# Layer one of a two-layer graph network: 512-column sums, a row in one operation, and words, bytes and stores in another order

## The chip, the cores and the metric

The kernel runs on one core of one Trainium2 chip. The metric is the device time of one execution, in microseconds (us); the time before is the median of three runs. A span is the time from the first to the last instruction of one profiled execution.

Names: TensorE (PE in the profile; PEld its weight loads), VectorE (DVE), ScalarE (ACT), GpSimd (POOL), SyncE (SP), which issues nearly all transfers.

## The reference

`x` is 4096 x 256, `adj` a 4096 x 4096 matrix of zeros and ones. Two layers follow each other, each with a residual and a layer norm. What matters of the reference:

```python
deg = jnp.maximum((adj != 0).astype(jnp.float32).sum(-1), 1.0)
# layer one
a_norm = dinv * (adjacency + eye) * dinv            # dinv = rsqrt(deg)
h0 = relu((a_norm @ x + x) @ W + b)
x = layernorm(x + h0)
# layer two
scores = s_left[:, None] + s_right[None, :]
e = where(adj_a != 0, exp(-leaky_relu(scores, 0.01)), 0.0)
x_a = (e / (sum(e, axis=1) + 1e-05)) @ (x @ W_sa)
x_b = adj_b @ (x @ W_gcnb) + b_gcnb
x = layernorm(x + sigmoid(attn_a * x_a + attn_b * x_b))   # attn: sigmoids of dots with Wa, Wb
```

## The kernel before

**Numbers in two parts.** A matmul's operand in fp32r has fewer digits than fp32, so a value is kept as a high part (rounded to fp32r) and a low part (the rest), and both are summed. `X` holds x @ W0 in this form: 32 tiles of 128 rows, in each 256 columns of high and 256 of low parts.

**Prologue** (to 38.8 us). TensorE transposes x and multiplies it by W0; ScalarE takes the high parts (`z_high`), VectorE the low parts (`z_low`).

**Layer one**, 32 tiles of 128 rows, m = 0 to 31. For each tile:

1. SP loads its 128 rows of `adj` in four quarters of 1024 columns (`raw_quarter`, line 356, 512 KB each). There are four buffers, one for each quarter; a quarter's load waits until ScalarE has converted that quarter of the tile before.
2. ScalarE turns a quarter into bytes and sums it for the degree (`to_bytes`, line 681). The quarter 0 waits until GpSimd's `degrees` of the tile before the last is done.
3. TensorE transposes the bytes, four to a 32-bit word, in two halves h of four transposes (`turn`, line 1272); ScalarE copies each half out of PSUM into `adjw`, which layer two reads again (`copy_words`, line 687).
4. VectorE turns the words into fp32r zeros and ones in four units of 1024 columns (`to_float`, line 924, into `af0`). A unit's buffer is free when TensorE has used it for the tile before.
5. TensorE sums the rows (`sum_unit`, line 1284): 4 units x 8 blocks of 128 x (high, low), 64 matmuls of 256 columns into one half of a PSUM bank.
6. VectorE's `combined` scales the sum by 1/degree and adds the own term `pre` (made by GpSimd in `own_z`), the bias, ReLU and x (lines 936, 940); `moments` takes mean and variance; GpSimd raises the variance to the power -1/2 (`norm_scale`, lines 558 and 560); VectorE's `normed` normalises the row, adds a shift (a 15th of one of its columns, so that the column can carry a one), and splits it into high and low parts in `x1p` (lines 966 to 975). Four dots with vectors `VB` (line 955) give the terms of layer two. GpSimd's `fix` writes the ones, and SP stores the row in `x1_dram` (`tile_out`) and loads the next x (`tile_in`).

TensorE's turn for tile m is written ahead of its sums for tile m - 1, and the other engines work on m, m - 1 and m - 2 at once. Each engine runs its own list in the order of the code, and waits on semaphores. `there(m)` is false for tiles outside 0 to 31; `after` waits if the value is positive; `past` has no meaning here.

In tiles 6 and 10 of its list SP spills one chunk of `adjw` (2 MB) to DRAM, since only six of the eight chunks fit.

**Layer two**: 8 blocks of 512 columns, 32 steps each. In a step ScalarE makes `af` (line 768) and the exponentials (line 772), VectorE multiplies and clips them to `em` (line 1040), ScalarE and GpSimd split `em` into `ehi` and `elo` (lines 781, 612), and TensorE does ten matmuls of 512 columns (lines 1379 to 1399). VectorE finishes tiles 30 and 31 among its first steps. Steps need the left terms `slB0`, which SP reads back from DRAM, and the rows `xs`.

**The end.** After the last step the sums are multiplied by the weights (line 1452), in eight products; the bias is added by a matmul of one row in fp32 (line 1459), and VectorE, ScalarE and GpSimd finish four tiles in a chain of small operations (`logits4` to `normed4`).

## Time and profile before

| | us |
|---|---|
| median of 3 runs (lowest 961.89, highest 963.09) | 963.02 |
| profiled execution, its own time | 956.34 |
| span of the profiled execution | 954.5 |
| busy: TensorE matmul / weight load | 944.2 / 838.7 |
| busy: VectorE / ScalarE / GpSimd | 691.5 / 667.6 / 571.0 |
| prologue, layer one, layer two with the end | 38.8, 272.7, 643.0 |

The stages are read from TensorE's timeline: the first turn of tile 1 at 38.76, the first matmul of layer two at 311.47. TensorE's granted clock is 0.997 of full speed over the span. Matmuls are pipelined and their ends are modelled, so the pace of TensorE is read from the starts of matmuls, not from the length of one.

### The profile page before, as it was taken

To read this page: it belongs to the slowest core of one execution; us is meant where nothing else is said; L and a number is where in the kernel's file an instruction comes from. 1 tells how busy PE (TensorE), PEld (TensorE's weight loads), DVE (VectorE), ACT (ScalarE), POOL (GpSimd) and SP (SyncE) were. 2 spreads that over 40 slices of the span, in tenths; PEclk is the share of its full clock that TensorE was granted. 3 is DMA by queue.
4 is the path that set the end of the run, shared out by engine and by line. 5 is a ranking of instruction groups with operands and counts; after the bars stand their busy time and mean duration, and the time that the engine had idled before them with its cause. 6 is when DMAs were issued, how large, how long until landed. Compare 5 with 4: busy or idle time off the path is not lost.

```text
span 954.5 us, 19791 instructions
## 1 busy us (share of the span) xinstructions
PE 944.2 (99%) x5554; PEld 838.7 (88%) x5554; DVE 691.5 (72%) x1387; ACT 667.6 (70%) x1233; POOL 571.0 (60%) x767
## 2 busy tenths in 40 slices
PE   9999999999999999999999999999999999999996
PEld 9999999999999788888888888888888888888885
DVE  5788888889888743577577667757757766875774
ACT  6876566666562787867867877777787786677773
POOL 0366667767775665565565555656565665665665
PEclk9999999999999999999999999999999999999998
DMA  9899998888884245434363433333343342434322
GB/s 319 242 314 375 365 330 285 288 288 300 295 285 141 67 160 186 189 139 154 117 231 112 140 123 115 143 108 142 113 146 118 108 161 99 154 104 148 121 93 72
DMA packets 54060, 176.42 MB, mean 185 GB/s; under 512 B 6370, under 2 KB 20482, under 8 KB 45186
## 3 DMA queue, kind: packets, MB, share of 16 engines
q1 hardware_dynamic: 54018, 175.94, 53.6%
q8 instruction: 16, 0.26, 0.1%
q14 instruction: 26, 0.21, 0.1%
HBM read 159.12 MB, written 16.79 MB: 184 GB/s over the span
## 4 chain that ended last, share of the span: by engine, by line
PE 97%; DVE 2%; ACT 0%; issue 0%; POOL 0%; POOLq 0%; DVEq 0%; ACTq 0%
PE bank L1284 25%; PE bank L1395 12%; PE bank L1399 12%; PE bank L1396 12%; PE bank L1380 12%; PE bank L1379 12%; PE bank L1413 4%; PE bank L1272 3%; PE bank L1326 2%; PE bank L1311 1%; PE bank L1258 0%; PE bank L1452 0%; DVE st L1224 0%; DVE w L1215 0%; PE bank L1429 0%
## 5 line engine op out<-in xcount | busy, mean ns | idle before, releaser
L612 POOL TENSOR_TENSOR elo<-em,ehi 128x512 fp32r<-128x512 f32 x256 | 338.6, 1323 | 249.4 <-ACT ehi L781 249.4
L1040 DVE SCALAR_TENSOR_TENSOR em<-bank,qsr,af 128x512 f32<-128x512 f32 x256 | 191.1, 749 | 180.6 <-ACT bank L772 175.8
L1284 PE MATMUL bank<-X,af 128*128 128x256 f32 x2048 | 253.1, 284 | 0.0
L1284 PEld LDWEIGHTS bank<-X,af 128*128 128x128 f32 x2048 | 247.4, 192 | 0.0
L768 ACT ACTIVATE af<-adjw 128x512 fp32r (+1 forms) x256 | 161.3, 630 | 100.3 <-PE bank L1380 89.6
L1395 PE MATMUL bank<-ehi,xs 128*128 128x512 f32 x512 | 199.5, 390 | 1.1 <-ACT ehi L781 1.1
L1379 PE MATMUL bank<-af,xs 128*128 128x512 f32 x512 | 199.8, 390 | 0.0
L1380 PE MATMUL bank<-af,xs 128*128 128x512 f32 x512 | 199.5, 390 | 0.0
L1396 PE MATMUL bank<-ehi,xs 128*128 128x512 f32 x512 | 199.4, 389 | 0.0
L772 ACT ACTIVATE bank<-slB,nsr 128x512 f32 (+1 forms) x256 | 173.1, 676 | 5.8 <-DVE em L1040 5.8
L781 ACT CAST ehi<-em 128x512 fp32r<-128x512 f32 x256 | 155.3, 607 | 6.7 <-DVE em L1040 6.7
L1399 PE MATMUL bank<-elo,xs 128*128 128x512 f32 x512 | 157.7, 389 | 0.0
L681 ACT ACTIVATE rowb<-raw 128x1024 uint8<-128x1024 f32 x128 | 134.7, 1055 | 21.4 <-DMA raw<-in_adj_dram 14.9
L1395 PEld LDWEIGHTS bank<-ehi,xs 128*128 128x128 f32 x512 | 96.1, 188 | 22.0 <-ACT ehi L781 1.6
L1399 PEld LDWEIGHTS bank<-elo,xs 128*128 128x128 f32 x512 | 96.0, 188 | 20.5 <-POOL elo L612 0.4
L1396 PEld LDWEIGHTS bank<-ehi,xs 128*128 128x128 f32 x512 | 96.1, 188 | 20.3
L1379 PEld LDWEIGHTS bank<-af,xs 128*128 128x128 f32 x512 | 96.1, 188 | 19.9 <-DVE otA_lo L1050 1.1
L1380 PEld LDWEIGHTS bank<-af,xs 128*128 128x128 f32 x512 | 96.1, 188 | 18.5
L924 DVE TENSOR_SCALAR af<-adjw 128x1024 fp32r (+1 forms) x128 | 89.4, 698 | 22.7 <-PE bank L1284 16.8
L687 ACT COPY adjw<-bank 128x512 f32<-128x512 f32 (+1 forms) x64 | 37.0, 580 | 74.5 <-PE bank L1272 74.5
L955 DVE SCALAR_TENSOR_TENSOR bank<-u,VB 128x256 f32<-128x256 f32 x128 | 54.5, 445 | 0.0
L560 POOL TENSOR_TENSOR rstd<-vare,consts 128x1 f32<-128x1 f32 x60 | 44.1, 735 | 4.7
(145 smaller groups left out, 1061.9 us busy)
## 6 DMA issues: line engine op xcount, KB each, us to landing
raw<-in_adj_dram SPq DMA_DIRECT2D x128, 512.0 KB, 5.5
xs<-x_parts SPq DMA_DIRECT2D x64, 1024.0 KB, 4.9
x_parts<-x1p SPq DMA_DIRECT2D x32, 256.0 KB, 5.6
xe<-x_parts SPq DMA_DIRECT2D x32, 256.0 KB, 3.9
xres<-in_x_dram SPq DMA_DIRECT2D x32, 128.0 KB, 5.4
adj_spill<-adjw SPq DMA_DIRECT2D x2, 2048.0 KB, 10.6
adjw<-adj_spill SPq DMA_DIRECT2D x2, 2048.0 KB, 9.3
X_in<-in_x_dram SPq DMA_DIRECT2D x7, 512.0 KB, 10.0
```

Of the source, the lines that this page charges most:

```text
L612: pool.tensor_tensor(elo[:, k % EH_SLOTS, :], em[:, k % EM_SLOTS, :], ehi[:, k % EH_SLOTS, :].bitcast(F32), ALU.subtract).then_inc(s_elo, 1)
L681: act.activation(rowb[:, t % 2, q * QUARTER:(q + 1) * QUARTER], raw[:, q, :], ACT.Copy, bias=ZERO, accum_out=degq[:, t % 2, q:q + 1]).then ...
L768: act.activation(af[:, k % AF_SLOTS, :], chunk, ACT.Copy, bias=-ZERO).then_inc(s_af, 1)
L772: act.activation(e1x[0 if first else k % 2][:, :], sl, ACT.Exp, bias=nsr[:, T * PACK + b:T * PACK + b + 1], scale=SLOPE - 1.0).then_inc(s_ ...
L781: act.copy(ehi[:, (k - 1) % EH_SLOTS, :], em[:, (k - 1) % EM_SLOTS, :]).then_inc(s_ehi, 1)
L1040: dve.scalar_tensor_tensor(out=em[:, k % EM_SLOTS, :], in0=e1x[0 if first else k % 2][:, :], scalar=qsr[:, col:col + 1], in1=af[:, k % AF_ ...
L1284: ins = pe.matmul(bank[i][:, 0:D], af0[:, unit, j * P:(j + 1) * P], X[:, unit * JU + j, part * D:(part + 1) * D], start=(unit == 0 and j = ...
L1379: pe.matmul(accA[c][:, :], hi[c], a, start=(k == 0), stop=False, skip_group_check=True)
L1380: ins = pe.matmul(accA[c][:, :], lo[c], a, start=False, stop=(k == NT - 1), skip_group_check=True)
L1395: pe.matmul(accE[c][:, :], hi[c], eh, start=(k == 0), stop=False, skip_group_check=True)
L1396: pe.matmul(accE[c][:, :], lo[c], eh, start=False, stop=False, skip_group_check=True)
L1399: ins = pe.matmul(accE[c][:, :], hi[c], el, start=False, stop=(k == NT - 1), skip_group_check=True)
```

## The change

It has seven parts.

- *Sums.* A matmul takes the high and the low part of X together, 512 columns, into a whole PSUM bank: 32 matmuls for a tile. `combined` then adds the two halves of the bank in two operations. The four transposes of a half stand ahead of the units 0 and 2, no longer all eight ahead of the unit 0.
- *Rows in one operation.* GpSimd works out a row's shift with its scale (`norm_shift`), so that VectorE normalises and shifts in one operation (`row`). The four vectors `VB` are changed once, at the start, so that dots with a shifted row come out right (`fold_vectors`; ScalarE sums the vectors for it). ScalarE makes the high part (`row_high`), VectorE the low part and two of the dots a tile later (`row_end`), GpSimd's `fix` comes a tile later. `u` has two buffers.
- *Units.* The fourth unit of a tile's words is turned into floats by ScalarE (`last_unit`), no longer by VectorE.
- *Bytes.* ScalarE's tile now starts with a copy of words, and its byte conversions are those of the next tile.
- *Transfers.* A row's store and the next load of x stand between the third and the fourth quarter of raw; a spill of 2 MB is cut into four of 512 KB, one for each tile; the left terms `slB0` are loaded ahead of the first two `xs`.
- *Seam.* VectorE's first exponential product stands ahead of the row of tile 30.
- *End.* The bias is a matmul of two rows (high and low part) in fp32r; the exponentials and reciprocals of two tiles go together; residual sums of three tiles move to GpSimd; x for the last tiles is loaded ahead of a store.

TensorE at the end of the prologue and the first tile of layer one. `bank<-W0s` are the last products of the prologue, `rowb` holds the bytes, `af` the floats. Before:

```order
L1326 MATMUL bank<-W0s,xT_hi 128x256 x2
L1326 MATMUL bank<-W0s,xT_lo 128x256
L1272 MATMUL bank<-ident,rowb 128x128 x8
L1284 MATMUL bank<-X,af_75 128x256 x64
L1272 MATMUL bank<-ident,rowb 128x128 x8
```

After:

```order
L1433 MATMUL bank<-W0s,xT_hi 128x256 x2
L1433 MATMUL bank<-W0s,xT_lo 128x256
L1380 MATMUL bank<-ident,rowb 128x128 x4
L1394 MATMUL bank<-X,af_76 128x512 x16
L1380 MATMUL bank<-ident,rowb 128x128 x4
```

Half of a tile's transposes have moved behind half of its sums, and 32 matmuls of 256 columns have become 16 of 512.

ScalarE, one tile in the middle of layer one, from the copy of the first half of the words (`adjw<-bank2`) on. `rowb<-raw` are the byte conversions. Before:

```order
L687 COPY adjw_49<-bank2 128x4x128
L681 ACTIVATE rowb_74,degq_53<-raw_73 128x1024 x2
L687 COPY adjw_49<-bank3 128x4x128
L681 ACTIVATE rowb_74,degq_53<-raw_73 128x1024 x2
L687 COPY adjw_49<-bank2 128x4x128
```

After:

```order
L741 COPY adjw_49<-bank2 128x4x128
L735 ACTIVATE rowb_75,degq_53<-raw_74 128x1024 x2
L767 ACTIVATE af0_76<-adjw_49 128x1024
L741 COPY adjw_49<-bank3 128x4x128
L735 ACTIVATE rowb_75,degq_53<-raw_74 128x1024
L754 CAST x1p_84<-u_83 128x256
L735 ACTIVATE rowb_75,degq_53<-raw_74 128x1024
```

The fourth unit (`af<-adjw`) has come in ahead of the second copy, and the high part of a row (`x1p<-u`) ahead of the last byte conversion.

GpSimd, one tile of layer one, from the degrees or the own term on. `vare` and `rstd` are the variance and its power -1/2, `row_sb` the shift, `xones` and `x1p` the fix, `pre` the own term. Before:

```order
L553 TENSOR_TENSOR rdeg<-rdeg,consts 128x1
L558 TENSOR_TENSOR vare<-mv,consts 128x1
L560 TENSOR_TENSOR rstd<-vare,consts 128x1
L571 TENSOR_TENSOR pre<-X 128x256
L575 TENSOR_SCALAR pre<-pre,rdeg 128x256
L578 TENSOR_TENSOR pre<-pre,b0B 128x256
L585 TENSOR_TENSOR xones<-x1p 128x1
L588 TENSOR_TENSOR x1p<-consts 128x2
```

After:

```order
L596 TENSOR_TENSOR pre<-pre,b0B 128x256
L602 TENSOR_SCALAR row_sb<-mv,u 128x1
L576 TENSOR_TENSOR vare<-mv,consts 128x1
L578 TENSOR_TENSOR rstd<-vare,consts 128x1
L608 TENSOR_SCALAR row_sb<-row_sb,rstd 128x1
L616 TENSOR_TENSOR xones<-x1p 128x1
L619 TENSOR_TENSOR x1p<-consts 128x2
L566 TENSOR_TENSOR degs<-degq 128x2
```

Two operations have come in around the power, the one behind it needs its result, and the fix has moved ahead of the degrees.

VectorE at the seam of the layers, from the moments of tile 30 on; `em` are the exponential products. Before:

```order
L946 BN_STATS stats<-u 128x6
L949 BN_AGGR mv<-stats 128x2
L966 TENSOR_SCALAR u<-u,mv,rstd 128x256
L970 TENSOR_SCALAR row_sb<-u 128x1
L972 TENSOR_SCALAR x1p<-u,row_sb 128x256
L955 SCALAR_TENSOR_TENSOR bank,dots<-u,VB 128x256
L975 SCALAR_TENSOR_TENSOR x1p<-u,row_sb,x1p 128x256
L955 SCALAR_TENSOR_TENSOR bank,dots<-u,VB 128x256 x3
L1040 SCALAR_TENSOR_TENSOR em<-bank,qsr,af 128x512 x2
L936 SCALAR_TENSOR_TENSOR u<-bank,rdeg,pre 128x256
L940 SCALAR_TENSOR_TENSOR u<-u,xres 128x256
L1040 SCALAR_TENSOR_TENSOR em<-bank,qsr,af 128x512 x3
```

After:

```order
L1033 BN_STATS stats<-u 128x6
L1036 BN_AGGR mv<-stats 128x2
L1068 TENSOR_TENSOR x1p<-u,x1p 128x256
L1046 SCALAR_TENSOR_TENSOR bank,dots<-u,VB 128x256 x2
L1148 SCALAR_TENSOR_TENSOR em<-bank,qsr,af 128x512
L1056 TENSOR_SCALAR u<-u,rstd,row_sb 128x256
L1046 SCALAR_TENSOR_TENSOR bank,dots<-u,VB 128x256 x2
L1020 SCALAR_TENSOR_TENSOR u<-bank,rdeg,pre 128x256
L1023 SCALAR_TENSOR_TENSOR u<-bank,rdeg,u 128x256
L1027 SCALAR_TENSOR_TENSOR u<-u,xres 128x256
L1148 SCALAR_TENSOR_TENSOR em<-bank,qsr,af 128x512 x2
```

The first product has moved ahead of the row of tile 30, and the combining of tile 31 ahead of the second product.

The diff, cut to its core:

```diff
+MEAN = -16.0
...
-            def spill(k):
+            def spill(k, piece):
                 sp.wait_ge(s_word, 2 * TPB * (k + 1))
-                sp.dma_start(spill_dram[k], adjw[:, slot_of(k), :, :].rearrange("p a n -> p (a n)"))\
+                groups = slice(piece * NG // PIECES, (piece + 1) * NG // PIECES)
+                words = slice(piece * NG // PIECES * CHUNK, (piece + 1) * NG // PIECES * CHUNK)
+                sp.dma_start(spill_dram[k][:, words], adjw[:, slot_of(k), groups, :].rearrange("p a n -> p (a n)"))\
                     .then_inc(s_spill, 16)
 
             def stream(m, t):
                 if there(m):
-                    raw_in(m, t)
+                    for q in range(3):
+                        raw_quarter(m, t, q)
                 if there(m - 5):
                     tile_out(m - 5, (t - 5) % TPB)
                 if there(m - 1):
                     tile_in(m - 1, (t - 1) % 4)
+                if there(m):
+                    raw_quarter(m, t, 3)
                 for k in range(SPILL):
-                    if isinstance(m, int) and m == TPB * (k + 1) + 2:
-                        spill(k)
+                    for piece in range(PIECES):
+                        if isinstance(m, int) and m == TPB * (k + 1) + 2 + piece:
+                            spill(k, piece)
...
-            sp.wait_ge(s_conv, 4 * NT)
-            xs_in(0, 0)
             sp.wait_ge(s_turn, 2 * NT)
             sp.wait_ge(s_slout, 16)
             sp.dma_start(slB0[:, :], sl_rows(0, TPB)).then_inc(s_slB[0], 16)
+            sp.wait_ge(s_conv, 4 * NT)
+            xs_in(0, 0)
...
+            def norm_shift(m, i):
+
+                pool.wait_ge(s_c0, TILE0 * m + AGGR0)
+                past(pool)
+                pool.tensor_scalar(shift[:, i:i + 1], mv[:, i, 0:1], MEAN, u[:, i, ONES:ONES + 1], ALU.mult, ALU.add)\
+                    .then_inc(s_shift, 1)
+                norm_scale(i, s_c0, TILE0 * m + AGGR0, s_rstd0, m)
+                pool.wait_ge(s_shift, 2 * m + 1)
+                pool.wait_ge(s_rstd0, 2 * m + 2)
+                past(pool)
+                pool.tensor_scalar(shift[:, i:i + 1], shift[:, i:i + 1], rstd[:, i:i + 1], SHIFT, ALU.mult, ALU.mult)\
...
             def tile(m, t):
+                if there(m - 2):
+                    norm_shift(m - 2, t % 2)
+                if there(m - 3):
+                    fix(m - 3, (t - 3) % 2)
                 if there(m):
                     degrees(m, t)
-                if there(m - 2):
-                    norm_scale(t % 2, s_c0, TILE0 * (m - 2) + AGGR0, s_rstd0, m - 2)
-                if there(m):
                     own_z(m, t)
-                if there(m - 2):
-                    fix(m - 2, t % 2)
...
+            def residual4(t):
+                pool.wait_ge(s_th4, t + 1)
+                pool.wait_ge(s_x4, t + 1)
+                pool.tensor_tensor(r4[:, t, :], w4[:, t, :], xe4[:, t, 0:D], ALU.add).then_inc(s_r4, 1)
...
+            def row_high(m, i):
+                act.wait_ge(s_c0, TILE0 * m + 4)
+                after(act, s_x1out[i], 8 * (m - i))
+                past(act)
+                act.copy(x1p[:, i, 0:D], u[:, i, :]).then_inc(s_x1h, 1)
...
+            def last_unit(m, slot, t):
+
+                act.wait_ge(s_word, 2 * m + 2)
+                after(act, s_mm, UNITS * m)
+                g, unit = JU // PACK, UNITS - 1
+                past(act)
+                act.activation(
+                    af0[:, unit, :].rearrange("p (g b i) -> p g b i", g=g, b=PACK),
+                    adjw[:, bass.ds(slot, 1), unit * g:(unit + 1) * g, t * P:(t + 1) * P].bitcast(U8)
+                    .rearrange("p a g (i b) -> p (a g) b i", b=PACK), ACT.Copy, bias=-ZERO).then_inc(s_af3, 1)
+
+            def tile(m, t, slot, before):
 
                 if there(m):
-                    to_bytes(m, t, 0)
-                    to_bytes(m, t, 1)
-                copy_words(m - 1, prev, (t - 1) % TPB, 0)
+                    copy_words(m, slot, t, 0)
+                if there(m + 1):
+                    to_bytes(m + 1, (t + 1) % TPB, 0)
+                    to_bytes(m + 1, (t + 1) % TPB, 1)
+                if there(m - 1):
+                    last_unit(m - 1, before, (t - 1) % TPB)
                 if there(m):
-                    to_bytes(m, t, 2)
-                    to_bytes(m, t, 3)
-                copy_words(m - 1, prev, (t - 1) % TPB, 1)
+                    copy_words(m, slot, t, 1)
+                if there(m + 1):
+                    to_bytes(m + 1, (t + 1) % TPB, 2)
+                if there(m - 2) and not (isinstance(m, int) and m == NT):
+                    row_high(m - 2, t % 2)
+                if there(m + 1):
+                    to_bytes(m + 1, (t + 1) % TPB, 3)
...
-                dve.scalar_tensor_tensor(out=ui, in0=sums[:, 0:D], scalar=rdeg[:, t, 0:1], in1=own,
-                                         op0=ALU.mult, op1=ALU.add).then_inc(s_pl, 2)
+                after(dve, s_dots, m - 1)
+                dve.scalar_tensor_tensor(out=ui, in0=sums[:, D:2 * D], scalar=rdeg[:, t, 0:1], in1=own,
+                                         op0=ALU.mult, op1=ALU.add).then_inc(s_pl, 1)
...
+            def row(m, t):
+
+                i, c = t % 2, m * TILE0
+                dve.wait_ge(s_shift, 2 * m + 2)
+                dve.tensor_scalar(u[:, i, :], u[:, i, :], rstd[:, i:i + 1], shift[:, i:i + 1], ALU.mult, ALU.add)\
+                    .then_inc(s_c0, 1)
...
             def normed(m, t):
-
-                i, c = t % 2, m * TILE0
-                ui = u[:, :]
-                dve.wait_ge(s_rstd0, 2 * m + 2)
-                dve.tensor_scalar(ui, ui, mv[:, i, 0:1], rstd[:, i:i + 1], ALU.subtract, ALU.mult)\
-                    .then_inc(s_c0, 1)
-                after(dve, s_x1out[i], 8 * (m - i))
-                dve.wait_ge(s_c0, c + 4)
-                dve.tensor_scalar(shift[:, i:i + 1], u[:, ONES:ONES + 1], SHIFT, None, ALU.mult).then_inc(s_shift, 1)
-                dve.wait_ge(s_shift, m + 1)
-                dve.tensor_scalar(x1p[:, i, 0:D], ui, shift[:, i:i + 1], None, ALU.add).then_inc(s_c0, 1)
+                row(m, t)
                 dot(m, t, 0)
-                dve.wait_ge(s_c0, c + 5)
-                dve.scalar_tensor_tensor(out=x1p[:, i, D:2 * D], in0=ui, scalar=shift[:, i:i + 1],
-                                         in1=x1p[:, i, 0:D].bitcast(F32), op0=ALU.add, op1=ALU.subtract)\
+                dot(m, t, 1)
+
+            def row_low(m, t):
+                i = t % 2
+                dve.wait_ge(s_x1h, m + 1)
+                dve.tensor_tensor(x1p[:, i, D:2 * D], u[:, i, :], x1p[:, i, 0:D].bitcast(F32), ALU.subtract)\
                     .then_inc(s_x1, 1)
-                dot(m, t, 1)
+
+            def fold_vectors():
+
+                dve.wait_ge(s_vsum, 4)
+                dve.scalar_tensor_tensor(out=vfold[:, 1, :], in0=VB[:, :, ONES], scalar=MEAN, in1=vfold[:, 0, :],
+                                         op0=ALU.mult, op1=ALU.add).then_inc(s_vfold, 1)
+                dve.wait_ge(s_vfold, 1)
+                dve.tensor_scalar(vfold[:, 0, :], vfold[:, 1, :], FOLD, None, ALU.mult).then_inc(s_vfold, 1)
+                dve.wait_ge(s_vfold, 2)
+                for v in range(4):
+                    dve.tensor_scalar(VB[:, v, :], VB[:, v, :], vfold[:, 0, v:v + 1], None, ALU.add)\
+                        .then_inc(s_vfold, 1)
+                dve.wait_ge(s_vfold, 6)
+                dve.memset(VB[:, :, ONES], 0.0).then_inc(s_vfold, 1)
+                dve.wait_ge(s_vfold, 7)
...
+            def row_end(m, t):
+                row_low(m, t)
+                dot(m, t, 2)
+                dot(m, t, 3)
 
             def tile(m, slot, t):
 
-                e = (t - 2) % TPB
                 if there(m - 2):
-                    combined(m - 2, e)
+                    combined(m - 2, (t - 2) % TPB)
+                    moments(m - 2, (t - 2) % TPB)
                 to_float(m, slot, t, 0)
-                if there(m - 2):
-                    moments(m - 2, e)
+                if there(m - 3):
+                    row_end(m - 3, (t - 3) % TPB)
                 to_float(m, slot, t, 1)
                 if there(m - 2):
-                    normed(m - 2, e)
+                    normed(m - 2, (t - 2) % TPB)
                 to_float(m, slot, t, 2)
-                if there(m - 2):
-                    dot(m - 2, e, 2)
-                    dot(m - 2, e, 3)
-                to_float(m, slot, t, 3)
...
                 for j in range(JU):
-                    for part in range(2):
-                        ins = pe.matmul(bank[i][:, 0:D], af0[:, unit, j * P:(j + 1) * P],
-                                        X[:, unit * JU + j, part * D:(part + 1) * D],
-                                        start=(unit == 0 and j == 0 and part == 0),
-                                        stop=(unit == UNITS - 1 and j == JU - 1 and part == 1))
+                    ins = pe.matmul(bank[i][:, :], af0[:, unit, j * P:(j + 1) * P], X[:, unit * JU + j, :],
+                                    start=(unit == 0 and j == 0), stop=(unit == UNITS - 1 and j == JU - 1))
                 ins.then_inc(s_mm, 1)
...
-                if there(m):
-                    for h in range(2):
-                        turn(m, i, h)
                 for unit in range(UNITS):
+                    if there(m) and unit % 2 == 0:
+                        turn(m, i, unit // 2)
                     sum_unit(m - 1, (i - 1) % 2, unit)
...
-                pe.matmul(qA_last[t][:, 0:D], ones4[0:1, :], bgB[0:1, :], start=False, stop=True,
+                pe.matmul(qA_last[t][:, 0:D], onesr[0:2, :], bias[0:2, :], start=False, stop=True,
                           skip_group_check=True).then_inc(s_qA4, 1)
```

## Rows read from the trace of the kernel before

**Rows 1.** Page, part 4: the last chain, shares of the span by engine.

```profile
PE 97%; DVE 2%; ACT 0%; issue 0%; POOL 0%; POOLq 0%; DVEq 0%; ACTq 0%
```

**Rows 2.** Timeline (start us, length us, engine, line, what): TensorE, layer one.

```profile
202.03 7.91 PE L1284 MATMUL bank<-X,af 128*128 128x256 f32 x64
209.78 1.04 PE L1272 MATMUL bank<-ident,rowb 128*128 128x128 f32 x8
210.57 7.92 PE L1284 MATMUL bank<-X,af 128*128 128x256 f32 x64
```

**Rows 3.** Timeline, TensorE, one step of layer two, ten matmuls.

```profile
500.99 0.39 PE L1379 MATMUL bank<-af,xs 128*128 128x512 f32 x1
...
503.25 0.28 PE L1413 MATMUL bank<-Wsa_sb_hi,otE_hi 128*128 128x258 f32 x1
```

**Rows 4.** Timeline, TensorE, four transposes of words in the prologue.

```profile
24.33 0.60 PE L1272 MATMUL bank<-ident,rowb 128*128 128x128 f32 x4
24.76 0.60 PE L1311 MATMUL bank<-ident,X_in 128*128 128x128 f32 x4
```

**Rows 5.** Timeline, ScalarE, layer one; in brackets the idle time before it.

```profile
210.51 0.59 ACT L687 COPY adjw<-bank 128x512 f32 x1 [3.29 <-PE bank L1272]
```

**Rows 6.** Groups by line and shape: count, busy us, mean ns, idle before.

```profile
L924 DVE TENSOR_SCALAR af<-adjw 128x1024 fp32r x80 | 55.4, 693 | 11.9 <-PE bank L1284 11.3
...
L768 ACT ACTIVATE af<-adjw 128x512 fp32r<-128x512 uint8 x64 | 40.3, 630 | 32.3 <-PE bank L1380 21.5 <-PE bank L1284 10.8
...
L936 DVE SCALAR_TENSOR_TENSOR u<-bank,rdeg,pre 128x256 f32<-128x256 f32 x32 | 15.1, 472 | 0.0
...
L551 POOL TENSOR_SCALAR degs<-degs 128x1 f32<-128x1 f32 x32 | 11.8, 369 | 6.5 <-POOL degs L549 6.5
L828 ACT ACTIVATE w<-w 128x256 f32<-128x256 f32 x28 | 11.7, 419 | 47.1 <-DVE w L1092 47.1
```

**Rows 7.** Windows: length, busy by engine (count), clock, DMA share, GB/s.

```profile
56.63:73.73 17.10, 17.10 (x148) 17.10 (x146) 15.06 (x41) 11.02 (x21) 11.66 (x26) 1.00 0.99 335
107.91:125.01 17.10, 17.10 (x148) 17.10 (x146) 14.72 (x40) 11.02 (x21) 11.09 (x25) 1.00 1.00 374
244.76:261.85 17.09, 17.09 (x147) 17.09 (x146) 15.15 (x41) 10.77 (x21) 13.11 (x26) 1.00 0.89 300
```

**Rows 8.** Waits, 160 to 300 us, GpSimd: us in total, times, longest.

```profile
POOL vare L558 <- DVE mv L949: 15.9, 17, 1.5
POOL xones L585 <- DVE x1p L975: 8.7, 16, 0.6
```

**Rows 9.** Timeline, GpSimd: the power in layer one, and at its end.

```profile
206.07 0.92 POOL L560 TENSOR_TENSOR rstd<-vare,consts 128x1 f32<-128x1 f32 x1
206.59 0.96 POOL L571 TENSOR_TENSOR pre<-X 128x256 f32 x1
...
308.21 0.55 POOL L560 TENSOR_TENSOR rstd<-vare,consts 128x1 f32<-128x1 f32 x1
```

**Rows 10.** Waits, 60 to 100 us, ScalarE.

```profile
ACT rowb L681 <- DMA raw<-in_adj_dram: 7.2, 5, 5.0
```

**Rows 11.** Line 356, loads of raw, 60 to 140 us: issue to landing.

```profile
DMA to landing us min/median/max: 3.5/5.6/12.2
```

**Rows 12.** Timeline, TensorE, the first two steps of layer two.

```profile
311.47 0.40 PE L1379 MATMUL bank<-af,xs 128*128 128x512 f32 x1
...
313.69 0.50 PE L1395 MATMUL bank<-ehi,xs 128*128 128x512 f32 x1 [1.12 <-ACT ehi L781]
...
315.64 0.40 PE L1379 MATMUL bank<-af,xs 128*128 128x512 f32 x1
```

**Rows 13.** Timeline, the last block's end, TensorE and VectorE.

```profile
938.47 0.69 PE L1459 MATMUL bank<-bgB,ones 1*128 1x256 f32 x2
939.09 0.39 PE L1452 MATMUL bank<-Wg_sb_hi,otA_hi 128*128 128x258 f32 x1
...
951.76 0.41 DVE L1250 TENSOR_SCALAR w<-r,mv,rs 128x256 f32<-128x256 f32 x1 [0.94 <-POOL rs L665]
```

191 lines of the change are left out of this document (118 added, 73 removed).

## The prediction

> **What bounds the kernel now.** I read the chain of work that ended last first: 97% of the span is TensorE, released by nothing but its own previous instruction [rows 1]. So only three kinds of change can count: fewer TensorE nanoseconds, a new wait on TensorE, and the places where TensorE already waits (the seam between the layers, the last block's end). The timeline of TensorE in the first layer is next [rows 2]: the reader sees a fixed beat. A tile's 64 matmuls of 256 columns start at 202.03 and end at 209.78, when the 8 transposes of the next tile start; the next tile's matmuls start at 210.57. That is 7.75 us of sums (121.1 ns each), 0.79 us of transposes, 8.54 us a tile, 32 tiles. Everything else in this layer has slack against that beat, and the question is what the slack becomes when the beat shortens.
>
> **The sums, 512 columns at once.** The before kernel loads the same 128x128 weights twice, for the high and the low half of X. After the change 32 matmuls of 512 columns do the work of 64. The first layer has none of that width, but the second has nothing else: ten in a step, and from the first of one step to the instruction behind the tenth it is 500.99 to 503.25, or 226 ns each [rows 3]. Same type, same weight size, same bank width, so I take 226 against 2 x 121.1 = 242 ns. A tile's sums become 32 x 0.226 = 7.23 us. The transposes are split into two groups of four; a group of four costs 0.43 us (24.33 to 24.76, [rows 4]), so 0.86 us where eight in a row cost 0.79. New beat: 7.23 + 0.86 = 8.09 us, 0.45 less. Over 31 tiles that is 14.0 us, and the last tile, which has no transposes, gives 7.75 - 7.23 = 0.5. Together **-14.5 us**, if TensorE stays the bound.
>
> Against this stands a rule. The Trainium skill (TensorE: Matmul & The Clock Gate, Back-to-back issue gap) gives N / 2.4 + 2.5 ns between matmuls when warm; by it two of 256 would be 218.3 ns and one of 512 would be 215.8, an estimate of 2.5 ns saved per pair and 2.6 us in the layer. The trace disagrees with both figures (242 and 226).
>
> **Who must keep up with 8.09 us.** *ScalarE* sits idle 3.29 us in each tile before it copies the words [rows 5], so 8.54 - 3.29 = 5.25 us are occupied. It gains the fourth byte-to-float conversion of a tile, 1024 wide; its 512-wide kin takes 0.63 us, so at most 1.26; and the high half of a row, 256 wide, at the 0.42 us of its 256-wide tanh [rows 6]. Sum 6.93: it keeps up, with 1.16 us over. *VectorE* is busy 15.15 us in the two tiles from 244.76, 7.58 a tile [rows 7]. It loses one conversion (0.69) and gains a second pass over PSUM for the low half (0.47, both [rows 6]); the row's four operations become two. At most 7.36: it keeps up. Three waits are added behind TensorE's back. ScalarE's high half waits for VectorE's row and for the store of the row two tiles earlier; behind it stands the tile's last byte conversion. VectorE's low half waits for that high half; behind it stand two dots and a conversion. SP's store waits for GpSimd's fix, now a tile later; behind it stand one load of x and the fourth quarter of raw. All three look back a whole tile or more, so I cost them nothing while GpSimd and the loads hold the beat; if that cover goes, the price is in the next two parts.
>
> *GpSimd* is the tight one. Of its 8.54 us it waits 15.9 / 17 = 0.94 for the moments and 8.7 / 16 = 0.54 for the low half [rows 8]: 7.06 occupied. It gains two 128x1 operations (0.37 each, [rows 6]), and the second must wait for the power that is now pipelined with the next operation: that one starts 0.52 after the power, while the power takes 0.92 [rows 9], so 0.40 more. Sum 7.06 + 0.74 + 0.40 = 8.20, over the beat by 0.11. Where VectorE leaves it alone the power takes 0.55 [rows 9]; with that the sum is 7.06 + 0.74 + 0.03 = 7.83. VectorE has less to do than before, so I take the middle, about 8.0. Being late is forgiven for a while: TensorE asks for ScalarE's conversion after 0.86 + 3 x 1.81 = 6.29 us of its tile. ScalarE has it after 0.43 (four transposes) + 0.59 (a copy, [rows 5]) + 2 x 1.02 (byte conversions, each a quarter of 5.25 less two copies) + 1.26 = 4.3: 2.0 us of cover. By the order the degrees that gate the byte conversions are some 1 us early (an estimate). So about 3 us of accumulated lateness cost nothing; at 8.20 it is 0.11 x 29 = 3.2. I add **0**.
>
> **The loads.** A tile reads four quarters of 512 KB, stores 256 KB and reads 128 KB: 2.49 MB, 308 GB/s at the new beat, against 374 seen [rows 7]. The eight tiles that also spill 512 KB need 3.01 MB, 372 GB/s: no reserve. The saturated stretches show 335 to 374 [rows 7]. At 335 such a tile takes 8.99 us, eight of them 7.2 us too long; at 374, nothing. In the middle, 355 GB/s, it is 0.4 x 8 = 3.2 us, of which the 2.0 us of cover above go off: **+1.2 us**, ends 0 and +7.2. In favour: before, ScalarE waited up to 5.0 us for raw [rows 10] when a whole 2 MB spill stood ahead of a quarter, and the beat did not move; now the spill goes out in quarters.
>
> **Start, seam, end.** Four sums of 256 columns on ScalarE (4 x 0.42 us) and as many on VectorE now lie before the first tile. TensorE needs their successor 6.29 us into that tile: **+0.3**, ends 0 and +2. At the seam, the first step of the second layer runs from 311.47 to 315.64, 4.17 us where a step costs 2.26, with 1.12 us waited for the first exponentials [rows 12]. VectorE used to finish a whole row before the first exponential product; now that product comes first, but a combine of the last tile still stands before the second. Of 1.9 us lost I take half back: **-0.9**, ends 0 and -1.9. The early load of the left terms is hidden either way: ScalarE's wait there was for TensorE. In the last block's end the bias is a matmul of one row in fp32, 938.47 to 939.09 or 0.62 us [rows 13], four times; as fp32r it should cost a 256-column matmul, 0.12: 2.0 us off TensorE. The residuals move from VectorE to GpSimd, which is slower, and x is loaded before rather than behind a store. The last VectorE operation waits on GpSimd, not on TensorE [rows 13], so I take **-1.5**, ends 0 and -2.5.
>
> **Sum.** -14.5 + 0 + 1.2 + 0.3 - 0.9 - 1.5 = -15.4 us. The profiled execution took 956.34 us (span 954.5), so its like would take 940.9. The median of the runs shown is 963.02, 0.7% more; I take the same difference there: **947.6 us**.
>
> **Rivals.**
> *GpSimd sets the beat.* If VectorE and GpSimd block each other as much as before and the two new operations suffer too, its tile is 8.4 us: 0.31 x 29 = 9.0 us late, 3 forgiven, +6.0: 953.6 us. For it: 0.92 against 0.55 for the same power [rows 9]. Against: VectorE drops work. The Trainium skill (SBUF — State Buffer, Who interferes with whom) has the two engines share a port pair under an exclusive lock; by that rule GpSimd waits out whole VectorE operations, and the trace agrees (0.37 us difference).
> *The loads set the beat in the eight spilling tiles*, at the 335 GB/s end: +7.2 in place of +1.2: 953.6 us.
> *The surplus goes with the columns.* If a first-layer matmul costs 121.1 ns per 256 columns however they are cut, the pair gains nothing and the split transposes lose 31 x 0.07 = 2.2: 963.0 + 2.2 + 0.3 - 0.9 - 1.5 = 963.1 us. Against it: 226 in [rows 3].
> *Late raw reaches TensorE: slower.* ScalarE's conversion for the current tile now stands behind two byte conversions, which wait for raw. A quarter's buffer is free for 8.09 - 1.02 = 7.1 us per beat and 2.0 us of cover follow, so a landing above 9.1 us stops TensorE. The worst landing before was 12.2 us, median 5.6 [rows 11]. If every spilling tile has one such, 8 x 3.1 = 25 us are lost: 963.0 - 16.6 + 25 = 971 us. It decides against the change from six such tiles on. Against it: 12.2 belongs to a 2 MB spill in one piece.
>
> **How the numbers follow.** Forecast 0.66 (its own range 943 to 952), GpSimd 0.16, loads 0.08, surplus 0.05, late raw 0.05. The range reaches to the GpSimd and load cases: 942.5 to 956.5. A measurement here tells 0.2%, about 2 us, from no change. Faster: 0.66 + 0.16 + 0.08 = 0.90; same: 0.05; slower: 0.05.
>
> **What would show it.** Right: in the first layer 32 matmuls of 512 columns in 7.2 to 7.3 us, transposes in fours, a beat of 8.05 to 8.15 us without a gap on TensorE, and the second layer starting near 297 us. Wrong: a TensorE gap before a tile's last unit (ScalarE or raw late), one before a tile's first units (VectorE late, and GpSimd busy all tile before it), or a pitch above 235 ns. A seam longer than 4.2 us or a bias matmul over 0.2 us breaks the smaller terms.

## The result and the profile after

The changed kernel takes **945.57 us** (median of 4 runs, 945.47 to 946.01), the kernel before 963.06 beside it: ratio 0.9822, 95% interval 0.9807 to 0.9837, 17.5 us less. The prediction said 947.6 (942.5 to 956.5). The two profiled executions tell another story: 956.34 us before and 946.01 after, spans 954.5 and 944.2, only 10.3 us. So there are two questions: why the traces moved by 10.3 and not by the 15.4 of the prediction's sum, and where the other 7 us are, which the prediction carried over as a fixed 0.7%.

TensorE still sets the end. The chain of waits after, page part 4 (before: [rows 1]):

```profile
PE 96%; DMA 1%; POOL 1%; DVE 1%; ACT 0%; issue 0%; SPq 0%; POOLq 0%; DVEq 0%; ACTq 0%
```

Its timeline in layer one (start us, length us, engine, line, what; before: [rows 2]), with the last tile and the first matmul of layer two:

```profile
204.23 0.60 PE L1380 MATMUL bank<-ident,rowb 128*128 128x128 f32 x4
204.59 3.92 PE L1394 MATMUL bank<-X,af 128*128 128x512 f32 x16
208.35 0.60 PE L1380 MATMUL bank<-ident,rowb 128*128 128x128 f32 x4
208.70 3.94 PE L1394 MATMUL bank<-X,af 128*128 128x512 f32 x16
212.48 0.60 PE L1380 MATMUL bank<-ident,rowb 128*128 128x128 f32 x4
...
291.15 11.18 PE L1394 MATMUL bank<-X,af 128*128 128x512 f32 x48
302.17 0.39 PE L1486 MATMUL bank<-af,xs 128*128 128x512 f32 x1
```

From 204.23 to 212.48 is one tile: 8.25 us (8.24 over many), against 8.54 before. Sixteen sums with the change to the transposes behind them take 204.59 to 208.35, 3.76 us or 235 ns each; four transposes 0.36. In the last 48 sums, with no transposes between, the pitch is (302.17 - 291.15) / 48 = 230 ns.

No gap stands in these rows. The waits of the other engines from 175 to 290 us (in total, times, longest; before: [rows 5, 8]) show how near it was:

```profile
ACT adjw L741 <- PE bank L1380: 21.4, 28, 1.4
DVE u L1020 <- PE bank L1394: 7.8, 14, 0.8
DVE u L1056 <- POOL row_sb L608: 7.6, 14, 0.5
POOL pre L593 <- POOL pre L589: 3.9, 14, 0.3
```

ScalarE waits for TensorE alone, never for raw. VectorE waits 0.54 us a tile for GpSimd. GpSimd waits almost only for its own last result (for VectorE 0.6 us in all, in three waits): it is full. Its timeline, the same operation three tiles in a row:

```profile
204.66 0.19 POOL L571 TENSOR_TENSOR rdeg<-rdeg,consts 128x1 f32<-128x1 f32 x1
...
208.74 0.91 POOL L578 TENSOR_TENSOR rstd<-vare,consts 128x1 f32<-128x1 f32 x1
...
212.98 0.19 POOL L571 TENSOR_TENSOR rdeg<-rdeg,consts 128x1 f32<-128x1 f32 x1
...
221.18 0.19 POOL L571 TENSOR_TENSOR rdeg<-rdeg,consts 128x1 f32<-128x1 f32 x1
```

8.32 and 8.20 us; 204.66 to 295.27 is eleven tiles, 8.237 each, a hair under TensorE's 8.245.

The loads, in windows (length, busy by engine, clock, DMA share, GB/s) and from issue to landing, 55 to 130 us (before: [rows 7, 11]):

```profile
87.40:103.60 16.20, 16.20 (x81) 13.33 (x80) 12.47 (x35) 13.24 (x25) 12.85 (x28) 1.00 1.01 373
```

```profile
DMA to landing us min/median/max: 4.0/6.0/7.1
```

The seam, TensorE and then VectorE (before: [rows 12]):

```profile
302.17 0.39 PE L1486 MATMUL bank<-af,xs 128*128 128x512 f32 x1
...
304.46 0.40 PE L1486 MATMUL bank<-af,xs 128*128 128x512 f32 x1
...
305.89 0.50 PE L1502 MATMUL bank<-ehi,xs 128*128 128x512 f32 x1 [0.35 <-ACT ehi L863]
...
307.83 0.40 PE L1486 MATMUL bank<-af,xs 128*128 128x512 f32 x1
```

```profile
305.33 0.75 DVE L1148 SCALAR_TENSOR_TENSOR em<-bank,qsr,af 128x512 f32<-128x512 f32 x1 [0.76 <-ACT bank L854]
306.00 1.49 DVE L1068 TENSOR_TENSOR x1p<-u,x1p 128x256 fp32r<-128x256 f32 x1
...
307.75 1.51 DVE L1046 SCALAR_TENSOR_TENSOR bank<-u,VB 128x256 f32<-128x256 f32 x1
...
309.19 0.74 DVE L1148 SCALAR_TENSOR_TENSOR em<-bank,qsr,af 128x512 f32<-128x512 f32 x1
```

The first step is down from 4.17 to 2.29 us, but the second takes 3.37 and the fourth 3.07, where a step costs 2.26. The second waits for VectorE's second product, which stands behind the combine of the last tile (at 303.83). For the fourth, VectorE does the rest of a row behind its third product in 3.2 us, two operations of it taking 1.5 us each, and the fourth product comes 3.9 us after the third. The stall was moved, not removed. By stages (first turn of tile 1, first matmul of layer two, first product of the last block's end, last VectorE operation):

| us | before | after | difference |
|---|---|---|---|
| up to layer one | 38.76 | 39.23 | +0.5 |
| layer one | 272.71 | 262.94 | -9.8 |
| layer two | 626.11 | 626.53 | +0.4 |
| the end | 14.18 | 12.73 | -1.5 |

### The profile page after: what moved, and what is told of

It is laid out like the page before. It is cut to its first block, busy times and chain, and to the rows that moved or that the text cites. A ratio compares the mean times of both kernels' runs of the same rounds, so it can differ in the third digit from the quotient of the medians.

```text
span 944.2 us, 17893 instructions
## 1 busy us (share of the span) xinstructions
PE 934.0 (99%) x4526; PEld 781.4 (83%) x4526; DVE 660.1 (70%) x1323; ACT 710.8 (75%) x1303; POOL 592.9 (63%) x839
## 4 chain that ended last, share of the span: by engine, by line
PE 96%; DMA 1%; POOL 1%; DVE 1%; ACT 0%; issue 0%; SPq 0%; POOLq 0%; DVEq 0%; ACTq 0%
PE bank L1394 25%; PE bank L1506 12%; PE bank L1487 12%; PE bank L1486 12%; PE bank L1503 12%; PE bank L1502 12%; PE bank L1520 4%; PE bank L1380 3%; PE bank L1433 2%; DMA X_in<-in_x_dram 1%; PE bank L1418 1%; PE bank L1559 1%; POOL elo L642 0%; PE bank L1536 0%; DVE otA_lo L1158 0%
## 5 line engine op out<-in xcount | busy, mean ns | idle before, releaser
L1394 PE MATMUL bank<-X,af 128*128 128x512 f32 x1024 | 250.9, 397 | 0.0
L1394 PEld LDWEIGHTS bank<-X,af 128*128 128x128 f32 x1024 | 187.7, 188 | 38.3
L1008 DVE TENSOR_SCALAR af<-adjw 128x1024 fp32r (+1 forms) x96 | 69.8, 727 | 4.9 <-issue 3.2
L914 ACT ACTIVATE w<-w 128x256 f32<-128x256 f32 x28 | 11.7, 418 | 47.1 <-DVE w L1200 47.1
```

What stands on the lines that cost most here:

```text
L1394: ins = pe.matmul(bank[i][:, :], af0[:, unit, j * P:(j + 1) * P], X[:, unit * JU + j, :], start=(unit == 0 and j == 0), stop=(unit == UNIT ...
```

## The experiments

**The kernel before, again.** Two runs, no edit. First with repeats:

> The kernel before, unchanged. Its profiled execution took 956.34 us and its other runs 961.9 to 963.7, while the changed kernel's profiled execution and its runs agree within 0.6 us. Theory: an execution of the kernel before has a lateness in the first layer that comes and goes (raw data or the spill late before some tiles), so a second trace shows TensorE gaps in layer one if it lands at 963, and none if it lands near 956. Rival: the difference is spread evenly (a slower pitch of every matmul): then a trace at 963 shows a beat of 8.7 us in place of 8.54 and no gap. If the new trace is near 956 as well, this run tells nothing of it.

Measured: 10 runs from 956.55 to 963.56, and its profiled execution fell at 956.82, without a gap in layer one; that trace alone explains nothing. The times tell more: beside the changed kernel and the experiments the kernel before ran 54 times, 10 of them at 956.6 to 957.3 and 44 at 960.8 to 964.1, with nothing between (medians 957.0 and 962.5). (Where the expectation for the old seam, below, says "7 of 23" near 957, the runs show 6.) None of the changed kernel's 4 runs lies apart from the others in this way. Then one more execution, after the next experiments:

> The kernel before once more, for a trace of an execution near 962. Theory (from the run with the old seam, whose trace has a granted clock of 0.87 and 0.90 in the stretches behind a wait of 2.7 us on TensorE at the seam): a trace at 962 has a longer wait at the seam and a granted clock under 1 behind it; one at 957 has neither and tells nothing new. Rival: at 962 the clock is 1.00 at the seam and the time lies elsewhere.

Measured: 962.69 us, span 960.9, a trace of the second group. Here is what the prediction could not see. TensorE and VectorE at the seam in this trace, the window's clock behind it (TensorE's busy time, clock, DMA share, GB/s), and last the same wait in the trace at 956.82:

```profile
313.21 0.40 PE L1379 MATMUL bank<-af,xs 128*128 128x512 f32 x1
...
318.25 0.79 PE L1395 MATMUL bank<-ehi,xs 128*128 128x512 f32 x1 [3.95 <-ACT ehi L781]
...
320.97 0.63 PE L1379 MATMUL bank<-af,xs 128*128 128x512 f32 x1
321.40 0.63 PE L1380 MATMUL bank<-af,xs 128*128 128x512 f32 x1
...
316.19 0.75 DVE L1040 SCALAR_TENSOR_TENSOR em<-bank,qsr,af 128x512 f32<-128x512 f32 x1
```

```profile
316.00:320.00 4.00, 1.75 (x4) 0.55 0.00 0
320.00:324.00 4.00, 4.00 (x12) 0.60 0.01 2
324.00:328.00 4.00, 4.00 (x20) 1.00 0.00 0
```

```profile
314.33 0.50 PE L1395 MATMUL bank<-ehi,xs 128*128 128x512 f32 x1 [1.07 <-ACT ehi L781]
```

VectorE's first product comes at 316.19, where it came at 312.26 in the other trace: VectorE is 3.9 us late, TensorE waits 3.95 us in place of 1.07, and from within that wait on its clock is at the lower level, 1.2 GHz, for some 7 us, of which it is busy for about 5 (0.43 us from one matmul to the next, 320.97 to 321.40, in place of 0.23). The first two steps take 11.1 us in place of 6.4, and layer one ends 1.0 us later: 5.7 of the 5.9 us between the two spans. So the second expectation's theory came true. The first one's did not, and neither did its rival: in this trace TensorE's only wait in layer one is 0.79 us in the last tile, for VectorE and not for raw, and its beat is 8.55.

VectorE's lateness comes from layer one. GpSimd and VectorE at the same point of a tile, first in the trace at 956.82, then in the one at 962.69:

```profile
206.23 0.18 DVE L949 BATCH_NORM_AGGREGATE mv<-stats 128x2 f32<-128x6 f32 x1 [0.16 <-DVE stats L946]
206.94 0.69 DVE L924 TENSOR_SCALAR af<-adjw 128x1024 fp32r x1 [0.53 <-PE bank L1284]
206.49 0.19 POOL L558 TENSOR_TENSOR vare<-mv,consts 128x1 f32<-128x1 f32 x1 [1.38 <-DVE mv L949]
```

```profile
207.96 0.18 DVE L949 BATCH_NORM_AGGREGATE mv<-stats 128x2 f32<-128x6 f32 x1 [0.16 <-DVE stats L946]
208.20 0.69 DVE L924 TENSOR_SCALAR af<-adjw 128x1024 fp32r x1
209.60 0.82 DVE L966 TENSOR_SCALAR u<-u,mv,rstd 128x256 f32<-128x256 f32 x1 [0.71 <-POOL rstd L560]
208.22 0.71 POOL L558 TENSOR_TENSOR vare<-mv,consts 128x1 f32<-128x1 f32 x1 [0.71 <-DVE mv L949]
```

In the first, VectorE has to wait 0.53 us for TensorE behind its moments, and in that pause GpSimd's 128x1 addition runs at once (0.19 us). In the second VectorE is a little late, does not have to wait, goes straight into the conversion; GpSimd's addition now takes 0.71, the root comes later, and VectorE waits 0.71 us for it. That makes it later still: its combine comes every 8.65 to 8.78 us where TensorE's beat is 8.55. It is a loop that feeds itself, at some 0.16 us a tile, covered until the last tile and the seam, where 0.8 and 3.9 us fall due.

The two traces also show where it begins. From the second combine on VectorE is half a microsecond later in the second trace (59.05 against 58.55, still 118.87 against 118.35), which does no harm at first. Then both have one slow tile, 8.77 us from combine to combine. In the first trace the pause for TensorE is still there behind it and the next combine comes after 8.32 us; in the second the pause is gone, GpSimd's addition takes 0.62 us at 130.00 and about 0.71 in every tile of layer one from there on but the last. What makes the half microsecond, in one execution and not in another, no run here shows.

**The wide sums alone undone.**

```
- ins = pe.matmul(bank[i][:, :], af0[...], X[:, unit * JU + j, :], ...)
+ for part in range(2):
+     cols = slice(part * D, (part + 1) * D)
+     ins = pe.matmul(bank[i][:, cols], af0[...], X[:, unit * JU + j, cols], ...)
```

> The changed kernel with each sum of 512 columns cut into two of 256 again (the halves of the same bank), everything else as changed. Theory (the wide sums are the gain in layer one): 64 matmuls at 121.1 ns are 7.75 us in place of 32 at 229.6 to 235 ns = 7.4 us, so the beat goes from 8.24 to about 8.55 us and the time up by 0.3 x 32 = 10 us, to 955. Rival (the surplus goes with the columns, and the gain came from the other parts): the beat stays and the time is 945 to 947. If the kernel before loses about 7 us more in its usual runs for another reason, 955 is also 8 us below its 963.

Measured: 955.90 us (954.98 to 956.23, 10 runs, one group), beat 8.545. (In this kernel one partial sum of 32 of the high half is left out; its matmuls are those of the kernel before in number and size.) The wide sums are worth 10.3 us, and all the rest of the change 1.1 against the 957.0 of the first group of the kernel before. And it has no second group: what ends the loop is not the wide sums but something in the rest of the change. In the changed kernel VectorE still pauses for TensorE, 7.8 / 14 = 0.56 us a tile; which part keeps that pause (the fourth unit on ScalarE, the row in one operation, the new order) no run takes apart.

**The wide sums alone, on the kernel before.** As above the other way round, with a second combine over the sums on VectorE.

> The kernel before with one part of the change alone: sums of 512 columns and the second pass over the sums on VectorE. Order of the rows, of the bytes, of the transposes and of the seam as before. TensorE alone would have a beat of 8.15 us in place of 8.54 (as measured with eight transposes in a row), 12.5 us less in layer one. Theory (the other parts of the change are what lets the engines keep up): VectorE, 7.58 us a tile before, has 0.48 us more and is bound at 8.1 or over with its waits, GpSimd stays at 7.1 us; the beat ends between 8.2 and 8.6 and TensorE shows waits for VectorE's floats or ScalarE's bytes; the fast runs 948 to 957. Rival (the wide sums need no cover): no wait, fast runs at 956.7 - 12.5 = 944. If the old seam is the cause of the second time of the kernel before, the runs fall in two groups 5 us apart here too.

Measured: **977.93 us**, ratio 1.0178 (1.0139 to 1.0217): the part that brings the gain makes the kernel slower when it stands alone. All 4 runs lie within 0.6 us, with no second group. TensorE's beat is 8.15 to 8.18 for six tiles, then 9.1 to 9.45. Waits from 100 to 290 us:

```profile
ACT rowb L681 <- POOL rdeg L553: 83.2, 21, 4.4
POOL vare L558 <- DVE mv L952: 31.5, 20, 1.8
...
PE bank L1286 <- DVE af L924: 16.1, 21, 1.0
DVE u L969 <- POOL rstd L560: 14.2, 20, 0.7
```

GpSimd waits 1.6 us a tile for VectorE's moments, VectorE 0.7 for GpSimd's root, and TensorE 0.8 for VectorE's floats: the loop again, now without the cover that an 8.54 beat gave. (ScalarE's long waits for GpSimd's degrees stop nobody: TensorE waits for VectorE alone.) Busy times gave VectorE 8.1 us; with the loop it needs 9.2. The expected range, 948 to 957, missed this by 21 us, because it left the loop out.

**Eight transposes in a row again.**

```
- if there(m) and unit % 2 == 0:
-     turn(m, i, unit // 2)
+ if there(m) and unit == 0:
+     turn(m, i, 0)
+     turn(m, i, 1)
```

> The changed kernel with the eight transposes of a tile in a row ahead of the first sums again, in place of two groups of four. Theory (a part of the missing 0.15 us of the beat is the switch between transposes and sums: 16 matmuls and a switch took 3.76 us, 235 ns each, while 48 without a switch took 229.6): one switch less per tile is worth up to 16 x 5.4 ns = 0.09 us, 31 tiles 2.7 us: 943. Rival (the second switch is hidden; what the split buys is that ScalarE gets the second half's words and unit order with cover): no change, or ScalarE's bytes come too late and TensorE gaps appear, 946 to 950.

Measured: 947.18 us (946.05 to 948.81, 6 runs), 1.6 slower. The first 17 tiles take 8.15 us: eight transposes 0.79 and 32 sums 7.36, 230 ns each, so the second switch does cost 0.09. Then tiles of 8.54 appear, with ScalarE late because of GpSimd. TensorE, then ScalarE:

```profile
178.10 1.40 PE L1380 MATMUL bank<-ident,rowb 128*128 128x128 f32 x8
...
186.64 1.40 PE L1380 MATMUL bank<-ident,rowb 128*128 128x128 f32 x8
...
180.00 1.06 ACT L735 ACTIVATE rowb<-raw 128x1024 uint8<-128x1024 f32 x1 [0.60 <-POOL rdeg L571]
```

From 178.10 to 287.85 the mean is 8.44 us. GpSimd kept pace at 8.15 for eight tiles, then took 8.2 to 8.7 (L571, from 129.65 on), and the lateness reached TensorE at 178: the prediction's rival, GpSimd at 8.4, appears once TensorE asks for 8.15. The expectation's price of the switch was right, and its rival (bytes too late, 946 to 950) came true.

**GpSimd relieved**, alone and then with the eight in a row: two of its 256-wide operations become one of VectorE.

```
- pool.tensor_scalar(pre[...], pre[...], rdeg[:, t, 1:2], 0.0, ALU.mult, ALU.add)
- pool.tensor_tensor(pre[...], pre[...], b0B[:, :], ALU.add)
+ dve.scalar_tensor_tensor(out=own, in0=own, scalar=rdeg[:, t, 1:2], in1=b0B[:, :], op0=ALU.mult, op1=ALU.add)
```

> The changed kernel with GpSimd relieved: of the three 256-wide operations on a tile's own row the multiplication and the bias (0.49 and 0.74 us and a wait of 0.28) become one operation of VectorE ahead of its combine. Theory (at a beat of 8.24 us TensorE sets the pace; GpSimd, at 8.235 without a wait, is just under it): the time stays at 945.6 within 0.5 us, and GpSimd waits about 1.4 us a tile for VectorE's moments. Rival (GpSimd sets the beat of 8.24 and TensorE follows it): the beat falls below 8.24 and the time by up to 5 us.

> GpSimd relieved as in the run before, and the eight transposes of a tile in a row. With the eight in a row alone the beat was 8.15 us for the first 17 tiles, then 8.44, with ScalarE waiting 0.5 us for GpSimd's degrees; the time was 947.2. Theory (GpSimd's 8.2 to 8.54 us a tile were what took the gain of the longer rows of sums away): 8.15 us in all tiles, 0.09 x 31 = 2.9 us less than the changed kernel, 942.7. Rival (the split is needed for ScalarE's own order, whatever GpSimd does): 946 to 948 as with the eight alone.

Measured: 946.24 alone, no gain (0.7 slower, 0.2 of it a later start; the kernel before's second group has medians from 962.2 to 963.1 in the five sets of runs, so the rest says little), with GpSimd now waiting 20.8 / 16 = 1.3 us a tile for the moments; 943.09 with the eight in a row, 8.15 us in every tile. Both theories held. So TensorE sets the changed kernel's beat, by 0.01 us, and GpSimd would set the next one.

**The seam.** The old order in the changed kernel: VectorE ends the whole row of the last tile but one ahead of its first product.

```
- step(0, 0, True)
- row(NT - 2, a)
- dot(NT - 2, a, 0)
- dot(NT - 2, a, 1)
- combined(NT - 1, b)
- step(1, 1, True)
+ normed(NT - 2, a)
+ row_end(NT - 2, a)
+ step(0, 0, True)
+ step(1, 1, True)
+ combined(NT - 1, b)
  for k in range(2, NT):
      step(k, k, True)
-     if k == 2:
-         row_end(NT - 2, a)
```

> The changed kernel with the old order at the seam: VectorE finishes the whole row of the last tile but one ahead of the first exponential product, and the last combine stands behind the second product. The kernel before shows two times in its runs, near 957 (7 of 23 runs, mean granted clock 0.997 or 0.998) and near 962 (16 of 23, 0.993 to 0.997); the changed kernel only one. Theory (the stall of TensorE at the old seam, 1.1 us in one piece, sets off the lower clock in most executions, so the new seam buys 5 us that no profiled execution showed): the runs fall in two groups again, one 1 to 2 us above 945.6, the other 5 us above that with a granted clock lower by 0.002 to 0.004. Rival (the second time comes from somewhere else in the kernel before, its loads or its last block): one group, at 945.6 to 947.5.

Measured: 948.82 us (948.03 to 949.28, 4 runs), one group, 3.3 us slower. TensorE waits 2.74 us for the first high half and 0.42 more, and the clock falls behind it (windows as above):

```profile
305.70 0.50 PE L1499 MATMUL bank<-ehi,xs 128*128 128x512 f32 x1 [2.74 <-ACT ehi L863]
```

```profile
300.00:310.00 10.00, 6.84 (x24) 0.87 0.06 22
310.00:314.00 4.00, 4.00 (x17) 0.90 0.00 0
```

Half right: a long wait at the seam brings the lower clock, but the old order alone gives no two groups. There is one, as the rival had it, yet above the rival's 945.6 to 947.5. The wait is longer here than in the first group of the kernel before (2.74 us against 1.07), since VectorE now waits 1.39 us for ScalarE's high half within the row, so this run does not copy the old seam; that the second group comes with the loop of layer one rests on the two traces of the kernel before. Then the rest spread out: second product ahead of the last combine, then the row, its low half and its dots one by one behind products 2 to 7 (ScalarE's high half and GpSimd's fix go with them, and the row of the last tile is spread likewise behind products 8 to 12).

```
  step(0, 0, True)
+ step(1, 1, True)
+ combined(NT - 1, b)
- row(NT - 2, a)
- dot(NT - 2, a, 0)
- dot(NT - 2, a, 1)
- combined(NT - 1, b)
- step(1, 1, True)
...
+ if k == 2: row(NT - 2, a, 1)
+ if k == 3: dot(NT - 2, a, 0); dot(NT - 2, a, 1)
+ if k == 5: row_low(NT - 2, a)
+ if k == 6: dot(NT - 2, a, 2)
+ if k == 7: dot(NT - 2, a, 3)
- if k == 2: row_end(NT - 2, a)
```

> The changed kernel with VectorE's rest of the last two tiles spread behind the first exponential products: the second product ahead of the last combine, row and dots of the tile before it one by one behind products 2 to 7. Theory (at the seam VectorE's burst behind product 2, 3.4 us with two operations of 1.5 us, stops steps 1 and 3 on TensorE, 3.37 and 3.07 us in place of 2.26): steps 1 and 3 fall to 2.3 us and the time by 1.5 to 2.0 us, to 943.6 to 944.1. Rival (TensorE waits there for GpSimd's low halves whatever VectorE does): the five first steps stay at 13.3 us and the time at 945.6.

Measured: 943.63 us (942.97 to 943.81, 6 runs), 1.9 less than the changed kernel; the first five steps take 11.37 us in place of 13.34 (five times 2.26 is 11.3).

**The spill in one piece.**

```
- PIECES = 4
+ PIECES = 1
```

> The changed kernel with each spill of the first chunks in one piece of 2 MB again, in place of four of 512 KB one tile apart. The prediction held a rival in which raw lands later than 9.1 us and stops TensorE, up to 3.1 us in each of eight tiles; in the changed kernel the slowest raw landing was 7.1 us and ScalarE never waited for raw. Theory (the pieces keep the landing short, and ScalarE's own lead, bytes half a tile ahead, covers the rest): with the whole spill the landing rises to 12 us or so, ScalarE waits for raw a few times, and TensorE has no wait or one of under 3 us: 945.6 to 948. Rival (the pieces are what keeps raw in time): TensorE waits two to eight times, 950 to 970.

Measured: 948.99 us (948.34 to 949.17, 4 runs), 3.4 slower. The slowest raw landing is 10.2 us, and TensorE waits before the last unit of a tile, twice, for ScalarE's conversion; ahead of that stand byte conversions that waited for raw (first row, for the first of the two):

```profile
84.22 1.06 ACT L735 ACTIVATE rowb<-raw 128x1024 uint8<-128x1024 f32 x1 [2.79 <-DMA raw<-in_adj_dram]
...
87.79 2.12 PE L1394 MATMUL bank<-X,af 128*128 128x512 f32 x8 [1.00 <-ACT af L767]
...
122.06 2.12 PE L1394 MATMUL bank<-X,af 128*128 128x512 f32 x8 [1.01 <-ACT af L767]
```

Each costs 1.3 us in the beat (5.41 in place of 4.12 for half a tile), 2.6 of the 3.4. The rival's place and cause were right, but its price of 950 to 970 was not; it is two waits, one for each spilled chunk, and the change holds them off.

**All together.** GpSimd relieved, eight in a row, the seam spread:

> The three edits together: GpSimd relieved, eight transposes in a row, and VectorE's rest of the last tiles spread behind the first products of layer two (alone 943.6, 1.9 us less than the changed kernel). If they add up: 945.6 - 2.9 - 1.9 = 940.8. If the spread rest is late again because VectorE has more to do at the seam, 942 to 943.

Measured: 942.22, the second of the two cases. VectorE's new operation stood behind the second product and took 1.49 us, and the combine behind it was late, so that TensorE waited:

```profile
298.68 1.49 DVE L1012 SCALAR_TENSOR_TENSOR pre<-pre,rdeg,b0B 128x256 f32<-128x256 f32 x1
...
301.32 0.50 PE L1512 MATMUL bank<-ehi,xs 128*128 128x512 f32 x1 [1.27 <-DVE u L1020]
```

So that operation goes to the front for the last tile:

```
  moments(NT - 2, a)
  row_end(NT - 3, b - 2)
+ own_part(NT - 1, b)
...
  step(0, 0, True)
```

> The three edits together (942.2 in the run before), with VectorE's operation on the last tile's own row moved ahead of the first exponential product. In the run before it stood behind the second product, took 1.49 us there (beside GpSimd's low half of 1.3 us) in place of 0.42, and TensorE waited 1.3 us for the combine behind it. Theory: that wait goes and the two gains add up, 940.8. Rival (the seam cannot take the extra operation, wherever it stands): 942.

Measured: **940.56 us** (940.11 to 940.99, 6 runs), ratio 0.9789 (0.9761 to 0.9817): 5.0 us faster than the changed kernel, the best here. TensorE has no wait left at the seam; layer one takes 259.9 us.

## Why the prediction was right, and by which errors

**What bounds it**: right. TensorE, before and after.

**The sums, -14.5**: the mechanism was right and the term mis-sized, -9.8. The step that failed is the 226 ns taken from layer two [rows 3]. In layer one a 512-column matmul costs 230 ns, and 235 with the change to a group of transposes behind every sixteen: 7.53 us of sums a tile where the working had 7.23. The transposes came out below the price taken, 0.71 us for 0.86. Beat 8.245 in place of 8.09. The run with narrow sums gives 10.3 us by the medians, and its trace 9.8 us in layer one (272.7 against 262.9). The Trainium skill (TensorE: Matmul & The Clock Gate, Back-to-back issue gap) has 215.8 ns for this width by its formula for a matmul on its own; 230 and 235 lie above it as 226 did, and the estimate of 2.6 us saved, worked out from that formula, is a quarter of the 10.3.

**Who must keep up**: right in the outcome, no engine stopped TensorE. ScalarE had room, as worked out. GpSimd was taken at about 8.0 with an end at 8.20; it is 8.237, over the upper end, and the 0 held only because the beat had not fallen to 8.09 either. Where TensorE ran at 8.15, with the eight in a row, GpSimd fell behind at 8.2 to 8.7. What the working missed is that busy times do not add up where two engines wait for each other: the wide sums alone had VectorE at 8.1 by the sum and 9.2 on the chip.

**Loads, +1.2**: nothing. 373 GB/s were reached at 87 us, the top end of [rows 7], and raw landed within 7.1 us. With the spill whole it is +3.4.

**Start, +0.3**: not seen. The +0.5 between the two profiled executions is no mark of the change: the first turn came at 39.44 in the kernel before's two other traces, later than the changed kernel's 39.23, and TensorE has no wait in the first tiles of layer one.

**Seam, -0.9**: about +0.1 (five steps 13.34 against 13.26). The second product was late as expected, 1.1 us in the second step. The step that failed is that only this product would be late: the rest of a row behind the third product was costed at nothing, and beside GpSimd's low halves it takes 3.2 us, 0.8 of them in the fourth step. The other 0.3 us that layer two gained in length has no cause in the rows here. The Trainium skill (SBUF — State Buffer, Who interferes with whom) would have told: by its exclusive lock a VectorE operation with both inputs in SBUF, such as the low half, waits out a GpSimd one that reads SBUF, and 1.49 us in place of 0.41 agrees with that. The prediction used that page for GpSimd in layer one and not here.

**End, -1.5**: -1.45. The bias matmul is 0.31 us (929.60 to 929.91) where 0.12 was expected and 0.62 stood before [rows 13]; the last operation moved from 951.76 to 941.43, of which layer one is the most. Each of the four bias products saved 0.31 us where 0.50 was expected, so that the end came out at the forecast is in part luck; no run takes its parts apart.

**From trace to median**: the step that failed outright. The profiled execution of before was not 0.7% under its runs by nature; it was one of the fifth that escape the loop and the lower clock. The changed kernel has no such loop, so the 6.7 us were not to be carried over. The sum of the terms was 5 us too hopeful and the carry 7 us too careful, and they cancelled: that 945.6 lies only 2 us from 947.6 is luck. The prediction's own signs of being right say the same, for none of them came: sums of 7.53 us a tile and not 7.2 to 7.3, a beat of 8.245 and not 8.05 to 8.15, layer two from 302.17 and not near 297. The drop from 963.06 to 945.57 is, by the runs, 10.3 for the wide sums, 1.1 for all the rest of the change against the first group, and 6.1 for the second group, which is gone.

## What to carry to other kernels

When a profiled execution lies 0.7% off its own runs, settle that before scaling a sum by it: look at the single times for groups, and get a trace of each. Between engines that answer each other inside a tile, count the loop of waits and not the busy time, and ask in which order of arrival it closes; slack on the bounding engine may be all that holds it open. Wide operations pay on the bounding engine only if the others can follow, and a stall that is taken from the first step of a stage has to be looked for in the second and the fourth.
